# Layer 1's quantised FFN: inner values of the own tokens kept in SBUF, one scale and down stage, GpSimd takes part

### What does this kernel compute?

```python
def quant_act_uint8(x):
    s = jnp.maximum(jnp.max(x), EPS) / 255.0
    q = jnp.clip(jnp.round(x / s), 0.0, 255.0) * s
    ...
def quant_linear(x, w, b):
    xq, s_in = quant_act_uint8(x)
    wq, s_w = quant_weight_int8_perchannel(w)
    bq = quant_bias_int32(b, s_in, s_w)
    return jnp.einsum('btd,fd->btf', xq, wq) + bq
h = jax.nn.relu(quant_linear(x, w1, b1))
return quant_linear(h, w2, b2)
...
x = x + jnp.tanh(g_ffn[1]) * _L1_ffn_ref(_layernorm(x, axis=-1), ...)
```

### Which lines change?

In the new first stage (`phase_q8_hidden`) the own two tiles come last; ScalarE copies their inner values from PSUM to a free part of `X` in SBUF, and VectorE reduces them from there. Of the fourteen other tiles, every second one has its last pair of units copied to SBUF by ScalarE, and GpSimd keeps the running maximum of these copies in three operations (subtract, cut at zero, add); one reduction of it stands at the end of the stage. GpSimd converts `x` from uint8 to bf16 in place of VectorE's clip and conversion. PSUM holds three slots of two banks, as before in sum. The stages `hidden` and `q8b` become one (`phase_q8_down`): the kept inner values are scaled, cut and converted in pieces of 1,024 columns, six on ScalarE and VectorE and two on VectorE alone; the down product sums in four PSUM banks over all 1,024 own tokens; the row bias is added to `x` ahead of time by GpSimd. Lines of the diff:

```diff
@@ -994,68 +994,6 @@
-def phase_hidden_scale(k, name, best, first, second, beta, gate, rows):
...
@@ -2223,191 +2161,332 @@
-def phase_q8_ffn(k, name, second, w1T, w2T, alpha, beta, row_bias, row_scale):
+def own_hidden(k):
+
+    return cols(k.X, OWN * SC * D, FC * OWN * S).rearrange("p (f t) -> p f t", f=FC)
+def phase_q8_hidden(k, w1T):
+    CT = TB // P
+    NT = k.NB * S // TB
+    LAST = NT - OWN * S // TB
+    tiles = list(range(NT - LAST, NT)) + list(range(NT - LAST))
+    PAIRS, SLOTS, HELD = FC // 2, 3, 2
...
+        xq, xb = ([ph.sb(f"{n}{i}", [P, CT * D], d) for i in range(2)] for n, d in (("xq", U8), ("xb", BF16)))
+        xqT = [ph.sb(f"xqT{i}", [P, DH * TB], BF16) for i in range(3)]
+        held = [ph.sb(f"held{i}", [P, 2 * TB]) for i in range(HELD)]
+        most, more = ph.sb("most", [P, 2 * TB]), ph.sb("more", [P, 2 * TB])
...
+        ps_h = [ph.ps(f"ps_h{i}", [P, 2 * TB]) for i in range(SLOTS)]
...
+        keep = own_hidden(k)
+        by_unit = lambda t: t.rearrange("p (f t) -> p f t", f=2)
+        best = k.hmax[:, :].rearrange("p (f n) -> p f n", f=FC)
+        pooled = lambda n, p: n < LAST and n % 2 == 1 and p == PAIRS - 1
+        by_act = lambda n, p: n >= LAST or pooled(n, p)
...
+                for n in range(NT):
+                    pe.wait_ge(xqT_ready, n + 1)
+                    for p in range(PAIRS):
+                        at = n * PAIRS + p
+                        if at >= SLOTS:
+                            before = divmod(at - SLOTS, PAIRS)
+                            pe.wait_ge(h_copied if by_act(*before) else h_reduced, read_up_to(*before))
+                        for f in range(2):
+                            j = 2 * p + f
                             for h in range(DH):
-                                mm = nc.tensor.matmul(bank((0 if second else c * FC) + j), w1T[:, h * F1 + j * P:h * F1 + (j + 1) * P],
-                                                      xqT[i][:, h * TB:(h + 1) * TB], start=h == 0, stop=h == DH - 1)
-                            mm.then_inc(h_done, 1)
-                            if second and j >= LAG:
-                                down(c, j - LAG)
-                            if j == 4 and n is not None:
-                                turn(n)
-                    if c is not None and second:
-                        for j in range(FC - LAG, FC):
-                            down(c, j)
-                tiles(pe, body)
-                if second:
-                    pe.wait_ge(h_read, NT * FC)
-                    keep_busy(k, ps_h[:, 0:512], 24)
+                                mm = nc.tensor.matmul(ps_h[at % SLOTS][:, f * TB:(f + 1) * TB], w1T[:, h * F1 + j * P:h * F1 + (j + 1) * P],
+                                                      xqT[n % 3][:, h * TB:(h + 1) * TB], start=h == 0, stop=h == DH - 1)
+                        mm.then_inc(h_done, 1)
+                        if p == 1 and n + 2 < NT:
+                            turn(n + 2)
+                pe.wait_ge(h_copied, read_up_to(NT - 1, PAIRS - 2))
+                keep_busy(k, ps_idle[:, :], 8)
...
+                        at = tiles[n] * CT + j
+                        nc.scalar.activation(xq[n % 2][:, j * D:(j + 1) * D], cols(k.X, at * D, D), ACT.Identity,
...
+                def queries(n):
+                    act.wait_ge(turned, n + 1)
+                    wait(act, h_done, (n - 2) * PAIRS)
+                    nc.scalar.activation(xqT[n % 3][:, :], ps_x[:, :], ACT.Copy).then_inc(xqT_ready, 1)
+
+                def copy(n, p):
+                    act.wait_ge(h_done, n * PAIRS + p + 1)
+                    if n >= LAST:
+                        out = keep[:, 2 * p:2 * p + 2, (n - LAST) * TB:(n - LAST + 1) * TB]
+                    else:
+                        i = n // 2
+                        wait(act, more_ready, i - HELD)
+                        out = by_unit((held[i % HELD] if i else most)[:, :])
+                    nc.scalar.activation(out, by_unit(ps_h[(n * PAIRS + p) % SLOTS][:, :]), ACT.Copy).then_inc(h_copied, 1)
+
+                act.wait_ge(unit_ready, 2)
+                for n in range(2):
+                    quantise(n)
+                queries(0)
+                quantise(2)
+                queries(1)
+                for n in range(NT):
+                    if n + 3 < NT:
+                        quantise(n + 3)
+                    if n + 2 < NT:
+                        queries(n + 2)
+                    for p in range(PAIRS):
+                        if by_act(n, p):
+                            copy(n, p)
...
+            @block.gpsimd
+            def _(pool):
+                def floats(n):
+
+                    pool.wait_ge(xq_ready, (n + 1) * CT)
+                    wait(pool, turned, n - 1)
+                    pool.tensor_copy(xb[n % 2][:, :], xq[n % 2][:, :]).then_inc(xb_ready, 1)
+
+                for n in range(4):
+                    floats(n)
+                for n in range(1, LAST, 2):
+                    if n + 3 < NT:
+                        floats(n + 3)
+                    i = n // 2
+                    pool.wait_ge(h_copied, i + 1)
+                    if i:
+                        wait(pool, most_ready, i - 1)
+                        pool.tensor_tensor(more[:, :], held[i % HELD][:, :], most[:, :], ALU.subtract).then_inc(more_ready, 1)
+                    if n + 4 < NT:
+                        floats(n + 4)
+                    if i:
+                        pool.wait_ge(more_ready, i)
+                        pool.tensor_scalar(more[:, :], more[:, :], 0.0, None, ALU.max).then_inc(more_cut, 1)
+                        pool.wait_ge(more_cut, i)
+                        pool.tensor_tensor(most[:, :], most[:, :], more[:, :], ALU.add).then_inc(most_ready, 1)
...
+                v.memset(k.hmax[:, :], -3.0e38).then_inc(filled, 1)
...
+                for n in range(NT):
+                    for p in range(PAIRS):
+                        if pooled(n, p):
+                            continue
+                        src = by_unit(ps_h[(n * PAIRS + p) % SLOTS][:, :])
+                        if n >= LAST:
+                            dve.wait_ge(h_copied, read_up_to(n, p))
+                            src = keep[:, 2 * p:2 * p + 2, (n - LAST) * TB:(n - LAST + 1) * TB]
                         else:
+                            dve.wait_ge(h_done, n * PAIRS + p + 1)
+                        v.tensor_reduce(best[:, 2 * p:2 * p + 2, n], src, AX.X, ALU.max).then_inc(h_reduced, 1)
+                    if n == NT - 1:
+                        dve.wait_ge(most_ready, LAST // 2 - 1)
+                        v.tensor_reduce(best[:, FC - 2:FC, 1], by_unit(most[:, :]), AX.X, ALU.max).then_inc(filled, 1)
...
+def phase_q8_down(k, w2T, best, first, second, beta, gate):
...
+    OT, PAIRS, RING = OWN * S, OWN * SC // 2, 4
+    BY_DVE = (7, 6)
+    ORDER = [0, 1, 7, 2, 3, 6, 4, 5]
+    by_act = [j for j in ORDER if j not in BY_DVE]
...
+                for i, j in enumerate(ORDER):
+                    pe.wait_ge(hb_ready, i + 1)
+                    for b in range(PAIRS):
+                        for c in range(2):
+                            t = 2 * b + c
+                            mm = nc.tensor.matmul(ps_d[b][:, c * D:(c + 1) * D], hb[j][:, t * P:(t + 1) * P], w2T[:, j * D:(j + 1) * D],
+                                                  start=i == 0 and c == 0, stop=i == FC - 1 and c == 1, skip_group_check=True)
+                        if i == FC - 1:
+                            mm.then_inc(summed, 1)
+                keep_busy(k, ps_row[:, :], 24)
...
+            def _(act):
+                act.wait_ge(beta_ready, 1)
+                for i, j in enumerate(by_act):
+                    if i >= RING - 1:
+                        act.wait_ge(hb_ready, ORDER.index(by_act[i - RING + 1]) + 1)
+                    nc.scalar.activation(hq[i % (RING - 1)][:, :], keep[:, j, :], ACT.Identity, scale=sc1[:, j:j + 1],
...
+            @block.gpsimd
+            def _(pool):
+                pool.wait_ge(copied, 2)
+                pool.tensor_tensor(row_shift[:, :], row_bias[:, :], row_scale[:, :], ALU.mult).then_inc(shift_ready, 1)
+                pool.wait_ge(shift_ready, 1)
+                for b in range(PAIRS):
+                    pool.tensor_tensor(chunks(x_pair(b)), chunks(x_pair(b)), twice(row_shift), ALU.add).then_inc(x_shifted, 1)
+                for b in range(2):
+                    pool.wait_ge(y_ready, b + 1)
+                    pool.wait_ge(x_shifted, b + 1)
+                    pool.tensor_tensor(x_pair(b), x_pair(b), y[b][:, :], ALU.add).then_inc(x_added, 1)
...
+                def to_floats(i, src):
+                    v.tensor_scalar(hb[ORDER[i]][:, :], src[:, :], 0.0, 255.0, ALU.max, ALU.min).then_inc(hb_ready, 1)
+
+                def from_act(i):
+                    at = by_act.index(ORDER[i])
+                    dve.wait_ge(hq_ready, at + 1)
+                    to_floats(i, hq[at % (RING - 1)])
+
```

(178 more changed lines are left out.)

97 lines of the change are left out of this document (16 added, 81 removed).

### What does the profiler show before the change?

The page is one execution under the profiler, slowest core; times in us unless marked ns, Lnnn a source line. Parts: engine busy times, 40 slices in busy tenths (PEclk is TensorE's granted clock), DMA queues, the critical chain, the costliest instruction groups (busy, mean ns, idle before and its releaser), DMA issues. The chain is left out here.

```text
span 1725.7 us, 26840 instructions; the slowest of 8 cores (1714.7 to 1725.7 us)
## 1 busy us (share of the span) xinstructions
PE 1431.4 (83%) x9623; PEld 941.3 (55%) x9623; DVE 1283.7 (74%) x2320; ACT 926.6 (54%) x1496; POOL 425.7 (25%) x539
## 2 busy tenths in 40 slices
PE   4698998899999799959977389996876799766698
PEld 3577776455443244438865268873333577535355
DVE  3789998699799978957769458885984766684653
ACT  3366665677477768876725434443544333266221
POOL 3467673000000000013340148774003000103100
PEclk7789999899999999979989789997987899898799
DMA  8222221343345456678858476772400000000000
GB/s 270 68 81 62 75 65 48 122 169 125 134 147 183 159 184 188 180 260 268 296 190 266 147 195 198 191 188 87 171 1 25 14 14 2 1 1 25 1 1 25
DMA packets 107011, 208.15 MB, mean 121 GB/s; under 512 B 14208, under 2 KB 51968, under 8 KB 105856
## 3 DMA queue, kind: packets, MB, share of 16 engines
q1 hardware_dynamic: 106880, 206.45, 37.9%
HBM read 132.94 MB, written 73.40 MB: 120 GB/s over the span
## 5 line engine op out<-in xcount | busy, mean ns | idle before, releaser
L1108 PE MATMUL q4b_ps_u<-X,wuT_high 128*128 128x512 f16 x384 | 115.9, 384 | 6.0 <-PEq L72 2.3
L1108 PE MATMUL q4c_ps_u<-X,wuT_high 128*128 128x512 f16 x384 | 115.7, 383 | 0.8 <-PEq L72 0.8
L1108 PE MATMUL q4a_ps_g<-X,wgT_high 128*128 128x512 f16 x384 | 114.2, 379 | 1.0 <-ACT X L1206 1.0
L265 PE MATMUL att_ps_o<-uq 128*128 128x256 f16 x384 | 55.8, 304 | 36.4 <-issue 32.1
L1658 PE MATMUL q4d_ps_d<-wdT_high,uq 128*128 128x256 f16 x384 | 66.1, 277 | 15.8 <-DVE uq L1603 15.8
L2389 DVE TENSOR_REDUCE hmax<-q8a_ps_h 128x2 f32<-128x1024 f32 x64 | 75.2, 1219 | 4.8 <-PE q8a_ps_h L2300 4.4
L2109 ACT ACTIVATE mlstm_E<-mlstm_ps_a 128x512 f32<-128x512 f32 x96 | 57.2, 596 | 38.3 <-PE mlstm_ps_a L2047 22.5
L2176 DVE TENSOR_TENSOR mlstm_C<-mlstm_ps_qk,mlstm_E 128x512 f32<-128x512 f32 x96 | 65.3, 682 | 12.7 <-PE mlstm_ps_qk L2068 10.9
L1108 PE MATMUL q4c_ps_u<-X,wuT_low 128*128 128x512 f16 x192 | 73.6, 383 | 0.0
L1108 PE MATMUL q4b_ps_u<-X,wuT_low 128*128 128x512 f16 x192 | 73.3, 382 | 0.0
L1108 PE MATMUL q4a_ps_g<-X,wgT_low 128*128 128x512 f16 x192 | 72.8, 379 | 0.0
(11 more groups left out here) (687 smaller groups left out, 4452.4 us busy)
## 6 DMA issues: line engine op xcount, KB each, us to landing
units<-q4a_gate SPq DMA_DIRECT2D x24, 512.0 KB, 2.7
q4b_gate<-units SPq DMA_DIRECT2D x24, 512.0 KB, 4.4
units<-q4b_gate SPq DMA_DIRECT2D x24, 512.0 KB, 5.2
q4c_prod<-units SPq DMA_DIRECT2D x24, 512.0 KB, 4.4
units<-q4c_prod SPq DMA_DIRECT2D x24, 512.0 KB, 5.2
q4d_o<-units SPq DMA_DIRECT2D x24, 512.0 KB, 7.1
values<-q4d_vp SPq DMA_DIRECT2D x32, 260.0 KB, 4.9
mlstm_va<-values SPq DMA_DIRECT2D x32, 260.0 KB, 3.7
```

Source lines behind the costliest of these rows:

```text
L265: mm = nc.tensor.matmul(out[:, c * D:(c + 1) * D], act[i][:, h * S + c * P:h * S + (c + 1) * P], w[j][:, h * D:(h + 1) * D], start=h + t = ...
L1108: mm = nc.tensor.matmul(out[:, b * TB:(b + 1) * TB], weights[:, h * H0 + j * P:h * H0 + (j + 1) * P], xp[:, (part * DH + h) * TB:(part * D ...
```

### What were the times without the change?

| what | us |
|---|---|
| median of 2 runs (1727.08 to 1730.11) | 1728.6 |
| the profiled execution's own time | 1727.45 |
| its span, slowest core (cores: 1714.7 to 1725.7) | 1725.7 |

### Did it help?

The edit saved 1.3% of the run time.

| | us |
|---|---|
| time after, median of 7 runs (1703.38 to 1709.12) | 1705.03 |
| time before, median of 6 runs on the same chips | 1726.77 |
| ratio | 0.9874, 95% interval 0.9860 to 0.9888 |
| span after, slowest core (cores: 1691.8 to 1703.8) | 1703.8 |

The kernel is 1.3% faster, some 22 us. One of the six runs before, and some runs of the experiments, had one die or both at a lower granted clock and took several per cent longer; the ratios, and the medians of the experiments, leave such runs out.

The account below looks back on a forecast made before the run. VectorE's reductions were to pace the first stage (9 us less), with GpSimd as full; matmuls at half clock, then a tail, the second (20 less). Sum 29 us less, 1 or 2 lost in misfits: 1701 us, range 1692 to 1714.

Parts of the forecast that it names:

- this stage 20 us: Scale chain to last statistics: own tokens' quantise, transpose and up product go; ends near 1309, 20 us less than the 45.
- The second stage's inside: Joined stage: beta near 1287.5, matmuls about 1291 to 1302, then 6.5 us of eviction, adds and statistics to about 1309.
- the 64 matmuls of the down product: Second stage, TensorE: 256 columns each, start near 1291 at half clock (granted 0.55 over the scale chain), end near 1302.
- the sum: Whole kernel: 9 us less in the first stage and 20 in the second, 29 together, 1 or 2 lost in misfits.
- the forecast's 11 us for the matmuls: Second stage: the down product's matmuls, at half clock, run from near 1291 to near 1302.
- The tail of 5.9 us instead of 6.5: End of second stage: eviction, adds and statistics in 512 column pieces take 6.5 us, to about 1309.
- the first stage's pace: First stage: VectorE's 49 reductions need 4.1 us a tile, taken as 4.2; stage 72.5 instead of 81.6, 9 us less.
- GpSimd's work for two tiles: First stage: GpSimd's conversions and running maximum for two tiles want about 8 us, as full as the other engines.
- the 1.06 us of a bf16 select of 1,024 columns: First stage: GpSimd price from the old profile, beside 1.27 us for a 512 column add.
- The danger named: First stage: GpSimd's 1024 column passes take twice the estimate; fourteen tiles at 7.5 us, 46 us more, 1747 us; over 2% slower: 0.04.

### Why was the prediction right, and where it was off?

The prediction said 1701 us, in a range of 1692 to 1714, and most likely within 2%. The time was 1705.03, ratio 0.9874 (0.9860 to 0.9888). Sign and range held; the gain of some 22 us was 6 less than the forecast's.

**Main cause of the gain: the own tokens' inner values are kept, and the scale, the down product and the tail are one stage.** The prediction gave this stage 20 us. Per core it went from 45.2 to 25.6 us, 19.6 less. With the new first stage but the old scale and second stages the kernel took 1725.9 us beside 1730.1 (ratio 0.9979, 0.9952 to 1.0007), so 18 us went with it. With the new second stage, and the conversions and maxima of the first back on VectorE, the kernel took 1715.3 us beside 1728.2 and the second stage 25.2, so its gain doesn't need the new first stage. Inside the stage the traces show where, on the slowest core of each kernel: from `beta` (the bias in units of the new scale, ready when the scale is) to the end of the down product 33 us before (1288.1 to 1321.1) and 16 after (1283.9 to 1299.9), since quantising, transposing and the up product of two tiles are gone from the path; another 2 us is the tail of evictions, additions and statistics (8.0 and 5.9 us). No run parts the kept values from the joining of the stages.

**The second stage's inside was foretold for a reason that half failed.** The step was that the 64 matmuls of the down product run at half clock from about 1291 to 1302 and set the end. On the chip they began 6.7 us after the stage's first row (foretold: 6.9) and ended after 19.2 (foretold: 17.9). They began at a granted clock of 0.50, and it rose to 1.00. What stretched them was VectorE: under GpSimd's additions of the row bias to `x` a conversion of 1,024 columns took 1.49 us instead of 0.42, TensorE waited 1.9 us for its input, and its granted clock fell back to 0.50. With those additions left out the down product took 8.5 us instead of 12.5 and the stage 22.6 us instead of 25.6. The change gave 3 us back by a collision that the sum did not hold. That the forecast's 11 us for the matmuls came near 12.5 is luck: a clock that rose sooner than foretold made up for part of the waits that were not foretold. The tail of 5.9 us instead of 6.5 hid some of the rest.

**The step that failed: the first stage's pace.** The prediction had GpSimd's work for two tiles at about 8 us and so 4.2 us a tile, 9 us less in all. GpSimd does five operations for two tiles: two conversions of `x`, and a subtraction, a cut at zero and an addition for the running maximum. The term mis-sized is the cut. Only the 1.06 us of a bf16 select of 1,024 columns stood for it in the sum, and the f32 maximum with a constant took 2.77. The additions (2.35) and conversions (1.04) were about as priced. So GpSimd's round was 9.44 us, and once it had lost the lead it has at the start, it stood end to end with no idle time and a tile took 4.72 us. Up to then, for the first 23 reductions, a tile took 4.1 us; afterwards VectorE's waits add up to 4.4 us. With the cut left out two tiles took 8.19 us and the stage 77.4 us instead of 81.8: that is 4.4 of the 5 us missing. The stage gained 4.0 us, not 9. In two other kernels with the same first stage it took 82.5 and 82.4 us, so the gain may be nearer 3.4.

**What the first stage's parts are worth.** The running maximum takes a reduction of every second tile from VectorE, but with it undone (four reductions a tile, GpSimd only converting) the stage took 81.5 us beside 81.8. The price of GpSimd's operations ate it: the load only moved from the engine that set the pace to one that then set it. With the maximum kept and the conversions back on VectorE, in the new order of the queues, the stage took 101.9 us; there the conversions slowed under GpSimd's arithmetic, and TensorE's granted clock fell in some rounds.

The danger named, GpSimd's passes at twice their price and its conversions queueing behind them so that a tile takes 7.5 us, was real in kind: one pass cost 2.6 times its price. It cost 0.5 us a tile in the later part, not 3.3, as the other passes kept theirs.

The rest of the gap is spread: the two stages gave 23.6 us per core, the slowest cores 22. The interval holds both, and no run was made on how the cores spread ahead of this stage.

### What carries over to other kernels?

When a value must be computed before its scale is known, keeping the part that is needed again is worth far more than shaving the pass that finds the scale: here 19.6 us against 4. When work is given to GpSimd, price each of its operations by a row of the same operation and type, and add up its round against the pace that is hoped for; a spare engine that is full sets the pace without looking guilty, since the rows name only the last link. An engine that runs in another's shadow can still slow it: look at the same operation's duration ahead of, under and after the overlap.

### What did the runs show of the hardware?

- A VectorE conversion of 1,024 int16 columns to bf16 took 0.42 us alone, 1.49 us under GpSimd's f32 additions in SBUF and 1.72 to 1.79 us under its f32 subtraction; a cut from f32 to int16 0.68 and 1.57. Leaving GpSimd's additions out brought all of them in that stage back to 0.42 and 0.69, on every core, so the overlap is the cause. The Trainium skill, page "SBUF — State Buffer", section "Who interferes with whom", says that VectorE's two-port modes and GpSimd take one shared pair of ports, and that the later one waits until the other's whole instruction is done. The traces agree in kind: 1.49 us is 0.42 and two thirds of one of the 1.5 us additions. VectorE's reductions beside GpSimd's maximum kept their 1.22 us, which agrees with that section's remark on reductions.
- GpSimd's maximum of 1,024 f32 columns with a constant took 2.77 us, more than its two-input additions of the same size (2.35), and its conversion from uint8 to bf16 1.04. The Trainium skill, page "GPSIMD Engine Reference", section "4.1 Engine selection", puts one-input work at roughly line rate and two-input work at about twice VectorE's time. The additions agree: two of 512 columns took GpSimd 2.49 us in the tail, and VectorE's products of two inputs of that size 0.62 us each. The conversion agrees with one column in about 1 ns, the pace of VectorE's reductions (1.13 us for 1,024 columns), though VectorE's own conversion from int16 took 0.42. The maximum with a constant does not agree, and the measurement decides.
- TensorE's granted clock followed its waits within the stage. Windows on core 7, PE alone (length, busy, clock):

```profile
1287.40:1289.00 1.60, 1.60 (x9) 0.50 0.00 0
...
1291.00:1293.10 2.10, 2.02 (x19) 1.00 0.00 0
1294.90:1296.10 1.20, 1.05 (x8) 1.00 0.00 0
...
1298.00:1299.60 1.60, 1.60 (x9) 0.50 0.00 0
```

Nine matmuls of 256 columns take 1.60 us at 0.50 and nineteen 2.02 us at 1.00. The last sixteen ran mostly at the low level, after a wait of 1.94 us, eight matmuls at 1.00 and another wait of 0.36. A wait of about 2 us did not always do it: with the maximum on GpSimd and the conversion on VectorE, sixteen matmuls of 512 columns took 5.30 us after a wait of 2.17 us and 3.62 after one of 2.10, on the same core.
